# Another order of the prologue in a fused embedding, attention and expert kernel

### Which function is being tuned?

```python
h = W[x] + 2.0 * (A[x] @ B)                 # embedding plus LoRA of rank 16
xn = layernorm(h)
q, k, v = (heads(xn @ Wi.T) for Wi in (Wq, Wk, Wv))
attn = softmax(causal(q @ k.T / 4)) @ v
h = h + attn @ Wo.T
h = h + shared_ffn(layernorm(h)) + routed_experts(layernorm(h))   # 4 of 16 experts
```

### Which lines change?

The LoRA rows of both sequences of a pair are gathered ahead of the two embedding rows, and get a semaphore of their own. The weights' low part is computed behind the first norm, not before the first LoRA. TensorE takes the first projections and the first scores ahead of the second pair's LoRA and the V projection; VectorE and ScalarE follow that order. Two waits in `embed` and `average` lose a wait on `w_lo` that had stood ahead of them.

```diff
@@ gather, on GpSimd, for every pair
             for s in range(2):
                 at = bass.IndirectOffsetOnAxis(ap=idx_pair[:, s:s + 1], axis=0)
+                nc.gpsimd.indirect_dma_start(out=a_rows[:, s, 0:RANK], out_offset=None, in_=lora_a_d,
+                                             in_offset=at).then_inc(a_in, 16)
+            for s in range(2):
+                at = bass.IndirectOffsetOnAxis(ap=idx_pair[:, s:s + 1], axis=0)
                 nc.gpsimd.indirect_dma_start(out=emb_rows[:, s, :], out_offset=None, in_=emb_d,
-                                             in_offset=at).then_inc(rows_in, 16)
-                nc.gpsimd.indirect_dma_start(out=a_rows[:, s, 0:RANK], out_offset=None, in_=lora_a_d,
                                              in_offset=at).then_inc(rows_in, 16)
@@ turn_a, on TensorE, for every pair
-            pe.wait_ge(rows_in, 64 * (pair + 1))
+            pe.wait_ge(a_in, 32 * (pair + 1))
@@ prologue of TensorE
         lora(0)
         turn_x(0)
-        pe.wait_ge(a_out, 1)
-        turn_a(1)
         pe.wait_ge(w_hi, 1)
         pe.wait_ge(w_lo, 1)
         project_k(0)
         project_q(0)
-        pe.wait_ge(embedded, 2)
-        lora(1)
-        project_v(0)
+        turn_a(1)
         qk_read(0)
         scores(0, 0, 0)
         scores(0, 0, 1)
+        lora(1)
+        project_v(0)
@@ embed and average, on VectorE, for every pair
-            dve.wait_ge(rows_in, 64 * (pair + 1))
+            dve.wait_ge(rows_in, 32 * (pair + 1))
...
-                need_before(dve, w_lo, 1, (embedded, n + 1))
+                dve.wait_ge(embedded, n + 1)
...
-                need_before(dve, w_lo, 1, (stats_done, n + 1))
+                dve.wait_ge(stats_done, n + 1)
@@ prologue of VectorE
+        dve.wait_ge(const_in, 64)
+        dve.wait_ge(zeros_set, 5)
+        low_a(0)
+        embed(0)
+        average(0)
+        norm(0)
         dve.wait_ge(w_hi, 1)
         nc.vector.tensor_tensor(attn_w[:, 1]..., probs[:]..., attn_w[:, 0]..., ALU.subtract).then_inc(w_lo, 1)
-        dve.wait_ge(const_in, 64)
-        dve.wait_ge(zeros_set, 5)
-        dve.wait_ge(w_lo, 1)
-        low_a(0)
-        embed(0)
-        average(0)
-        norm(0)
         low_x(0)
-        low_a(1)
         low_k(0)
         low_q(0)
+        low_a(1)
+        dve.wait_ge(w_lo, 1)
+        mask_scores(0, 0, 1)
         embed(1)
         average(1)
+        mask_scores(0, 2)
         norm(1)
-        mask_scores(0, 0, 1, 2, 3)
+        mask_scores(0, 3)
@@ prologue of ScalarE
         high_x(0)
-        high_a(1, 0)
         high_k(0)
         high_q(0)
+        high_a(1, 0)
+        exponents(0, 0)
+        exponents(0, 1)
         widen_v(0, 0)
         widen_v(0, 1)
-        exponents(0, 0)
-        exponents(0, 1)
```

More of the change, by code:

```diff
@@ L172, in attention_block @@
     const_in, b_in, w_in, idx_in = sem("const_in"), sem("b_in"), sem("w_in"), sem("idx_in")
-    rows_in, piece_in = sem("rows_in"), sem("piece_in")
+    rows_in, a_in, piece_in = sem("rows_in"), sem("a_in"), sem("piece_in")
     zeros_set, b_scaled, w_hi, w_lo = sem("zeros_set"), sem("b_scaled"), sem("w_hi"), sem("w_lo")
```

### What did one profiled run look like?

One profiled execution on the slowest core, in us unless ns is written; L12 is line 12 of the kernel. 1 busy time (PEld: TensorE's weight loads), 2 busy tenths in 40 slices (PEclk: granted clock), 3 DMA queues, 4 the chain that ended last, 5 costly groups with the idle time before them and its releaser, 6 DMA issues.

```text
span 1441.1 us, 37458 instructions
## 1 busy us (share of the span) xinstructions
PE 1357.4 (94%) x11076; PEld 1140.9 (79%) x11076; DVE 1094.4 (76%) x4760; ACT 947.5 (66%) x3316; POOL 595.5 (41%) x690
## 2 busy tenths in 40 slices
PE   3899999999999999998699999999989999999997
PEld 2788888888888888887588888888867888878786
DVE  3799999999999999998477777777655566655564
ACT  1788988889888988888455555545434444544444
POOL 3322332233322332330245544454566556555555
PEclk9899999999999999999799999999989999999999
DMA  1000000000000000000022222121346566666565
GB/s 54 21 18 26 26 25 18 22 26 26 21 18 26 26 25 18 23 26 6 9 79 72 94 83 77 67 90 69 124 102 104 101 99 104 103 99 99 100 103 78
DMA packets 66866, 83.12 MB, mean 58 GB/s; under 512 B 10192, under 2 KB 59760, under 8 KB 66544
## 3 DMA queue, kind: packets, MB, share of 16 engines
q0 software_dynamic: 32384, 47.29, 17.1%
q1 hardware_dynamic: 34288, 33.43, 8.3%
HBM read 33.94 MB, written 46.74 MB: 56 GB/s over the span
## 4 chain that ended last, share of the span: by engine, by line
PE 41%; DMA 4%; DVE 2%; issue 2%; POOL 2%; ACT 1%; POOLq 0%; ACTq 0%; DVEq 0%
PE gate_ps L1138 12%; PE out_ps L1162 7%; PE gate_ps L1078 6%; PE up_ps L1078 5%; PE out_ps L1090 5%; DMA out<-silu,xs 3%; PE up_ps L1151 2%; PE misc_ps L1044 1%; DMA expert_rows<-pad,pad_slot 1%; PE aux_ps L1124 1%; PE misc_ps L1037 1%; PE misc_ps L1124 1%; PE aux_ps L1060 1%; POOL expert_rows L941 1%; DMA expert_rows<-rows,slot_int 0%
## 5 line engine op out<-in xcount | busy, mean ns | idle before, releaser
L659 ACT ACTIVATE probs<-probs,neg_max 128x128 f32<-128x128 f32 x1024 | 396.5, 391 | 23.3 <-DVE recip L484 15.2
L975 POOL DMA_INDIRECT out<-silu,xs x140 | 217.9, 1556 | 150.4 <-ACT silu L1544 142.6
L476 DVE CUSTOM_DVE_ANT_0 probs<-scores_ps,mask 128x128 f32<-128x128 f32 x1024 | 228.1, 281 | 10.2 <-issue 10.2
L1138 PE MATMUL gate_ps<-ffn_hi,xT 128*128 x560 | 213.3, 422 | 3.3 <-DVE xT L1415 3.3
L659 ACT ACTIVATION_READ_ACCUMULATOR probs<-probs,neg_max 128x1 f32 x1024 | 194.4, 190 | 0.0
L228 POOL TENSOR_TENSOR rstd<-var_eps,minus_half 128x2 f32<-128x2 f32 x32 | 23.2, 726 | 398.9 <-DVE var_eps L533 398.9
L344 PE MATMUL turn_ps<-ident,probs 128*128 128x128 f32 x1024 | 150.3, 280 | 9.6 <-ACT probs L659 7.2
L1421 DVE TENSOR_TENSOR hid<-gate_ps,silu 128x256 f32<-128x256 f32 x140 | 59.4, 424 | 110.6 <-ACT silu L1534 110.4
L941 POOL DMA_INDIRECT expert_rows<-rows,slot_int x128 | 126.5, 988 | 39.5 <-issue 30.3
L1534 ACT ACTIVATE silu<-gate_ps 128x256 f32<-128x256 f32 x140 | 54.0, 385 | 130.2 <-PE gate_ps L1138 130.2
L344 PEld LDWEIGHTS turn_ps<-ident,probs 128*128 128x128 f32 x1024 | 114.2, 142 | 30.1 <-issue 26.3
(11 more groups left out here) (196 smaller groups left out, 3602.7 us busy)
## 6 DMA issues: line engine op xcount, KB each, us to landing
xs<-expert_rows SPq DMA_DIRECT2D x140, 132.0 KB, 2.6
out<-h SPq DMA_DIRECT2D x16, 512.0 KB, 3.1
piece<-in_ffn_w SPq DMA_DIRECT2D x32, 144.0 KB, 2.2
out<-silu,xs POOLq DMA_INDIRECT x140, 3.9
expert_rows<-rows,slot_int POOLq DMA_INDIRECT x128, 2.5
probs<-in_attn_w SPq DMA_DIRECT2D x1, 1024.0 KB, 4.9
emb_rows<-in_emb,idx_pair POOLq DMA_INDIRECT x64
a_rows<-in_lora_a,idx_pair POOLq DMA_INDIRECT x64
```

Of the source, the lines that this page charges most:

```text
L476: last = nc.vector.tensor_tensor_reduce(probs[:, 4 * g + j, :], scores_ps[g][:, j * P:(j + 1) * P], mask[:], 1.0, NEVER, ALU.add, ALU.min, ...
L659: last = nc.scalar.activation(probs[:, j, :], probs[:, j, :], ACT.Exp, bias=neg_max[:, j:j + 1], scale=-1.0, accum_out=sums[:, j:j + 1])
L975: nc.gpsimd.indirect_dma_start(out=out_d, out_offset=at, in_=silu[:, t % 2, D:2 * D], in_offset=None, compute_op=ALU.add).then_inc(result_ ...
L1138: mm = nc.tensor.matmul(gate_ps[t % 2][:].rearrange("p (w n) -> p w n", w=2), xT[:, 0, a, k, at:at + P], both_w[b][:, :, k, bass.ds(column ...
```

### What were the times without the change?

| what | value |
| --- | --- |
| time, median of three runs | 1447.07 us (1444.22 to 1447.15) |
| time of the profiled execution, and its span | 1442.8 us, 1441.1 us |
| TensorE busy over the span | 1357.4 us (94%) |
| VectorE, ScalarE, GpSimd busy | 1094.4 us, 947.5 us, 595.5 us |
| first product of the K projection of pair 0 starts | 28.04 us |
| first copy of transposed probabilities (ScalarE, first step of the loop) starts | 41.48 us |
| TensorE busy in 0 to 16, 16 to 28, 28 to 42 us | 0.66, 3.01, 8.79 us |
| TensorE busy in 64 to 86 us, and granted clock there | 21.55 us, 1.00 |

### Faster or slower?

New time over old: 0.9898, so faster.

The changed kernel took 1431.93 us (median of 6 runs, 1427.62 to 1438.88) against 1446.92 us (6 runs, 1443.59 to 1452.9) for the kernel before: ratio 0.9898, 95% interval 0.9866 to 0.9929, so 15 us less, and by the interval between 10.3 and 19.4 us. The profiled execution of the changed kernel had a span of 1430.3 us. The profiled execution of the kernel before took 1442.8 us, less than any of the six in this comparison, so the two traces differ by 10.8 us in span and not by 15.

What follows compares the result with a forecast made beforehand. TensorE was taken to pace the steady attention, and one chain of short steps across engines to set the loop's start. 1447.1 less 12.1 for the earlier start and 1 for the clock gave 1434 us, range 1430 to 1439.

Steps and rivals of the forecast that it cites:

- The LoRA rows land 2.56 us earlier.: Ahead of the loop: the second sequence's LoRA rows, gathered second instead of fourth, land about 2.56 us earlier.
- The LoRA's low part no longer waits behind the weights' low part, 4.3 us.: Ahead of the loop: the LoRA rows' low part, ready at 15.64 us against 11.31 for the high part, saves 4.3 us.
- The K projection no longer waits 4.0 us for the second pair's gather.: Ahead of the loop: the first K projection loses its 4.0 us wait for the second pair's gather and transposes.
- The weights' low part gives back about 0.4 us.: Ahead of the loop: the weights' low part, now between first norm and low part of x, costs about 0.4 us.
- These together: K projection 10.4 us earlier, at 17.5 us.: Ahead of the loop: sum of the savings before the first K projection, 10.4 us, from 28.04 to near 17.5 us.
- From there to the first mask 6.9 us instead of 9.4.: First K projection to first mask: without the second pair's steps between, about 6.9 us instead of 9.4, 2.5 us saved.
- Widening V behind the first exponents costs 0.8 us: Ahead of the loop: widening V behind the first exponents instead of before them costs 0.8 us.
- the loop starts about 12.1 us earlier: Loop start: all prologue terms together bring it about 12 us earlier, counted as 12.1 in the total.
- the terms without it: Ahead of the loop: the 10.4 us before the K projection and 2.5 us to the first mask, without V's widening.
- About 1 us back from TensorE's clock, as the gaps ahead of the loop shrink.: First 22 us of the loop: granted clock was 0.80; shorter gaps before it may return some, counted as 1 us.
- the forecast 13.1: Whole kernel: the 12.1 us of the earlier loop start and the 1 us of clock, both taken off 1447.1.
- The loop may become slower, as its gathers and waits changed in every pair.: All later pairs: half a microsecond more in each of 30 loop turns costs 15 us, about 1450 us; slower 0.03.

### Why was the prediction right?

The main cause, worth about half of the gain: the first pair's projections and masks no longer stand behind the second pair's steps. In the kernel before, TensorE's first K projection stood behind the transposes of the second pair's LoRA rows, and the first mask behind that pair's LoRA, V projection, embedding and norm. With those steps moved alone the kernel took 1437.1 us instead of 1447.06, and with the whole change but for this move it took 1439.91 us, where the whole change reached 1431.93. The other half is the first pair's own path: the low part of its LoRA rows is computed 5.8 us earlier (9.83 us instead of 15.64), as the rows come sooner and the weights' low part no longer stands ahead of it.

The first product with V shows how the parts join: 54.05 us before, 47.35 with the second pair's steps moved alone, 50.23 with the gathers alone, 51.92 with the weights' low part alone, and 41.80 with all three. The single parts are worth 6.7, 3.8 and 2.1 us, 12.6 together, and the whole 12.25. That the sum comes so near is partly chance. Alone, the new gather order also shortens the wait for the second pair's rows, and the moved low part leaves that wait in place; in the whole, where that wait is gone, these two give the first pair 1.6 and 4.2 us.

- *The LoRA rows land 2.56 us earlier.* A size was off: their transposes came 1.6 us earlier (10.23 to 8.62 us), still released by the gathered rows. From the start of the last LoRA gather to the transposes it took 3.34 us instead of 2.44. The DMA engines were busier then (share 0.67 from 5.0 to 8.5 us, against 0.20 from 7.5 to 10.2 us before), which may be why; no run tested it.
- *The LoRA's low part no longer waits behind the weights' low part, 4.3 us.* Right: it now starts 0.1 us behind its high part.
- *The K projection no longer waits 4.0 us for the second pair's gather.* Right, 3.85 us: it now starts 0.15 us behind the low part of x.
- *The weights' low part gives back about 0.4 us.* It was 0.2 us at most: the low part of x started at 17.60 us, when its high part had been ready at 17.38.
- *These together: K projection 10.4 us earlier, at 17.5 us.* It came at 18.43 us, 9.6 us earlier; the rows of the first gather are most of the difference.
- *From there to the first mask 6.9 us instead of 9.4.* It took 25.90 - 18.43 = 7.47 us. The K and Q projections together took 0.66 us longer than before (from the start of one to the end of the other 4.83 us instead of 4.17): the prediction took their pace as fixed, but they now stand earlier, when TensorE still ran more slowly (2.90 and 2.13 us, against 2.74 and 1.60).
- *Widening V behind the first exponents costs 0.8 us, and the loop starts about 12.1 us earlier.* The loop's first transposes on TensorE, which do not wait for the widening, came 11.5 us earlier (40.09 to 28.58), where the terms without it make 12.9. ScalarE's first copy of transposed probabilities, which stands behind it, came 10.9 us earlier (41.48 to 30.60). So the widening cost about 0.6 us, and the prologue gave 1.2 us less than forecast.
- *About 1 us back from TensorE's clock, as the gaps ahead of the loop shrink.* The direction was right and the size varies. TensorE's idle time just ahead of the loop fell from 3.49 us to at most 0.2. The first turn of the loop took 13.96 and 14.24 us in two executions before, 13.22 and 10.86 us in two after; in the last of these the granted clock did not fall. So the first product with V came 12.25 us earlier in one pair of traces and 14.7 us in the other, around the forecast 13.1. No run separates the shorter gap from the rest of the move.
- *The loop may become slower, as its gathers and waits changed in every pair.* It did not: from the first product with V to the last LoRA transposes it took 590.15 us before and 590.50 after.

The measured medians differ by 15 us, more than the 12.25 us of the first traces, whose spans differ by 10.8 us. The excess goes with the second pair's steps. In the two kernels in which they were moved, the time fell about 3 us more than the first product with V did (10 against 6.7 us with these steps alone, 15 against 12.25 with the whole change). With these steps alone the interval, 7.8 to 13.9 us, leaves the 6.7 out; with the whole change, 10.3 to 19.4 us, it holds the 12.25. In the three others the two agree within about 1 us (2.8 against 3.8 with the gathers alone, 2.2 against 2.1 with the weights' low part alone, 7.2 against 6.4 with both). The granted clock over the whole execution goes the same way: 0.985 in the mean of either of the two, 0.980 to 0.982 in the kernel before and in the three others. So a smaller loss to the clock than the one traced is the likeliest source, but it is not shown: in the traces the stage behind the last LoRA transposes is no shorter (796.9 and 798.4 us before, 798.0 and 800.3 us after). That the forecast total came within 2 us of the median is in part luck: the prologue gave 1.2 us less than it counted, and what came on top of the prologue gave more than its 1 us.

### What carries over to other kernels?

In a prologue, follow the last wait ahead of the first step of the steady loop: an engine that takes its list in order will wait for the next tile's data ahead of work that is ready, and moving that wait behind the ready work was worth more than either shortening of the first tile's path alone (6.7 us at the first product with V, against 3.8 and 2.1). Shortening one of two chains that meet gives only what the other allows: moving the weights' low part freed 4.2 us of the first pair's path but moved the meeting point by 2.3. And what was saved ahead of a loop whose slowest engine is nearly always busy was still there at the loop's end (590.15 us of loop before, 590.50 after). A shift of the loop's start is therefore read off the trace better than off the times, which differed by 9 us among six executions of the kernel before.

### What did the runs show of the hardware that was not expected?

**A gather by index stops beside a VectorE subtraction of two SBUF tiles.** In the three kernels in which the 2.28 us split of the weights ran beside a gather, that gather took 2.94 us; the first gather of the same pair took 1.04 us where the split had been done before: in the kernel before, with the gathers alone and with the second pair's steps alone. The next gather started 3.25 us behind it in the changed kernel (15.66 to 18.91), against 1.35 us before (21.53 to 22.88), so the longer time is not only one of the profile's rough ends. In the changed kernel the split ran from 15.40 to 17.68 us and the gather ended at 18.60, 0.92 us behind it, about the 0.96 us that a gather takes by itself; the other traces with the overlap give 0.91 to 0.92 us too. It looks blocked, not slowed. The Trainium skill, "SBUF — State Buffer", section "Who interferes with whom", says that a `tensor_tensor` with both inputs in SBUF contends with GpSimd's reads, but infers that descriptor generation, which needs the write side, is not stalled by it. Here the gather was; that it reads its indices from SBUF would fit the first statement of the Trainium skill, and no run here isolates it. In the changed kernel this costs nothing visible, as the rows are needed only behind the projections: their transposes at 23.10 us follow the Q projection without a wait. With the weights' low part moved alone, and with only the second pair's steps put back, it lies on the path.

**A view can print a granted clock of 1.00 where the trace has no clock record.** The first K projection of the changed kernel took 2.90 us in a stretch that the view gives as 1.00. The second pair's also took 2.90 us, at 0.50, and 1.67 us in the second trace of the changed kernel, at 1.00. The trace's first clock record starts only at 22.32 us, and at 30.43 us in the kernel before; both are at 1.00. The Q projection, which in the changed kernel runs across that moment, took 2.13 us, and 1.60 us in the kernel before, where it starts behind it (30.61 us). So up to the first record TensorE ran at the pace of the lower level, 1.2 GHz, and the view's 1.00 ahead of it is no reading.

**The clock's fall at the loop's start differs between executions.** Two executions of the changed kernel differed in whether the clock fell there at all, and by 1.9 us at the first product with V (41.80 and 39.91 us). TensorE had been idle for 3.4 to 3.9 us ahead of the loop in the kernels with the second pair's steps in their old place (3.49, 3.42 and 3.88 us in the brackets of the first transposes; 3.52 with the gathers alone), and from about the end of that gap the clock was at its lower level for 10.2 us in every trace of them. Where the steps were moved, TensorE had been idle for at most 0.2 us, and the clock was low for 6.8, 3.4 or 0 us.
